# A patch-embedding, state-space and mixture-of-experts layer: Silu as one activation, wide transposes and step-size weights, B and C by sequence, running sums in two products, order rewritten

### What is the reference?

```
h = einsum(patches(x), W) + b + pos                       # 128 images x 196 tokens x 192
n = layernorm(h)                                          # and again inside, with ln_w, ln_b
zxbcdt = xn @ in_proj_w                                   # z 384, xBC 512, dt 6
xBC = silu(causal_conv1d(xBC, conv_w, conv_b))            # 4 taps; x 384, B 64, C 64
dt = softplus(dt + dt_bias);  A = -exp(A_log)
scan over 196 tokens: hs = hs * exp(dt*A) + (dt*x) B;  y = hs . C
y = (y + x*D) * silu(z);  y = y * rsqrt(mean(y*y) + eps) * rms_w
h = h + n + ((y @ out_proj_w) * sigmoid(xn @ gate_w + gate_b)) @ out_w + out_b
m = layernorm(h)
h = h + expert_shared(m) + sum over the 2 best of 3 routed experts of w_e * expert_e(m)
expert(m) = (silu(m @ gate) * (m @ up)) @ down            # 192 -> 384 -> 192
```

### Which lines change?

- Silu becomes one activation of ACT: for z, for the convolution and for the expert tiles 5 to 11 (`TANH_TILES` keeps tanh for tiles 0 to 4). The DVE products of `silu` and `gate_z`, and of `expert_gate` for tiles 5 to 11, are gone, as are the buffers zb, zt and convt. Silu is in another activation table than exp and tanh, so the compiled program holds 30 table loads on ACT where it held 1: four in each full turn. Factors of one half move into other constants.
- B and C are written by sequence into the partition halves, each [128, 196]: four activations of 64x196 for one of 128x392 and two DVE products. `g0` makes the products of both sequences, each with a contraction over 64 partitions; `g1` has no matmul of its own.
- The transposes of `ta/tb` and `t2a/t2b` are all 128 wide (the rows have 64 columns of padding), and the step-size products take 128 columns of weights for 98.
- The running sums are two products for three.
- ORDER, PROLOGUE and EPILOGUE are rewritten. At the start `bias` comes behind `embed` and `norm1`.

```diff
+    embed0 embed1 norm1 store cb0 f0 cb1 h0 keep g0 comb0 f1 xn1 g1 h1 w0 w1 f2 xt3 h2 w2 comb1 cb2 f3 xt2 xt1 xt0
+    split h3 f4 comb2 h4 ta tb w3 cb3 f5 d00 dt y0 comb3 y1 soft0 cb4 h5 cb5 w4 soft1 s0 f6 d01 s1 z1 comb4 soft2
...
-OTHER_STEPS = ("s", "glow", "norm", "soft", "conv", "silu", "w", "gate", "split", "store", "base", "sz", "xn", "keep")
+OTHER_STEPS = ("s", "glow", "norm", "soft", "conv", "w", "gate", "split", "store", "base", "xn", "keep")
...
+    wproj@0 piece0@0 embed0@0 piece1@0 piece2@0 piece3@0 embed1@0 norm1@0 bias@0 xn1@0 piece4@0 piece5@0 ta@0 wout@0
+    piece6@0 tb@0 dt@0 split@1 soft0@0 x0@0 soft1@0 z2@0 piece7@0 x1@0 soft2@0 conv0@0 soft3@0 soft4@0 soft5@0 z1@0
...
+TANH_TILES = (0, 1, 2, 3, 4)
...
-        zb, zt = sb("zb", [128, NI, T]), sb("zt", [128, NI, T])
-
-        w1a_raw = zb[:, :, :].rearrange("p k t -> p (k t)")[:, 0:W1_COLS]
-        w1b_raw = zt[:, :, :].rearrange("p k t -> p (k t)")[:, 0:W1_COLS]
+        w1_raw = sb("w1_raw", [128, 2 * W1_COLS])
...
-        bs, cs = sb("bs", [128, T]), sb("cs", [128, T])
+        bs, cs = sb("bs", [128, TOKENS]), sb("cs", [128, TOKENS])
...
-            def tanh_conv(g, k):
+            def silu_conv(g, k):
 
                 act.wait_ge(conv_ready.sem, conv_ready.at(g, k + 1))
-                if silu_ready.any(g, k + 1 - 4):
-                    act.wait_ge(silu_ready.sem, silu_ready.at(g, k + 1 - 4))
-                A(convt[:, k, :, :], conv[:, k, :, :], ACT.Tanh, scale=0.5).then_inc(convt_ready.sem, 1)
+                if k < NI:
+                    if g and k == 0:
+                        act.wait_ge(emptied.sem("y2", g - 1), emptied.at("y2", g - 1))
+                        act.wait_ge(full.sem("xt3", g - 1), full.at("xt3", g - 1))
+                    A(xs[:, k, :].rearrange("p (s t) -> p s t", s=SEQS), conv[:, k, :, :], ACT.Silu).then_inc(silu_ready.sem, 1)
+                    return
+                if g:
+                    act.wait_ge(full.sem("g1", g - 1), full.at("g1", g - 1))
+                else:
+                    act.wait_ge(s_const, CONSTS)
+                for n, dst in enumerate((bs, cs)):
+                    for s in range(SEQS):
+                        ins = A(dst[s * STATE:(s + 1) * STATE, :], conv[n * STATE:(n + 1) * STATE, k, s, :], ACT.Silu)
+                ins.then_inc(silu_ready.sem, 1)
 
             def project_z(g, k):
 
                 u = f"z{k}"
                 act.wait_ge(full.sem(u, g), full.at(u, g))
-                if zs_ready.any(g, k + 1 - NI):
-                    act.wait_ge(zs_ready.sem, zs_ready.at(g, k + 1 - NI))
+                if y2_ready.any(g, k + 1 - NI):
+                    act.wait_ge(y2_ready.sem, y2_ready.at(g, k + 1 - NI))
                 n = PROJ_AT[u]
-                A(zb[:, k, :], mix(u, g)[:, 0:T], ACT.Identity, bias=pbias[:, n:n + 1],
-                  scale=1.0 / WSCALE).then_inc(act_front.mark(), 1)
-                act.wait_ge(act_front.sem, act_front.now())
-                A(zt[:, k, :], zb[:, k, :], ACT.Tanh, scale=0.5).then_inc(emptied.sem(u, g), 1)
+                A(zs[:, k, :], mix(u, g)[:, 0:T], ACT.Silu, bias=pbias[:, n:n + 1],
+                  scale=1.0 / WSCALE).then_inc(emptied.sem(u, g), 1)
 
             def gate_tanh(g, k):
...
+                    if t in TANH_TILES:
+                        A(ft[:, t % 2, c], gate_ps[t % 2][:, c], ACT.Tanh, scale=0.5).then_inc(ft_ready.sem, 1)
+                    else:
+                        A(ft[:, t % 2, c], gate_ps[t % 2][:, c], ACT.Silu).then_inc(ft_ready.sem, 1)
...
-            def silu(g, k):
-
-                dve.wait_ge(convt_ready.sem, convt_ready.at(g, k + 1))
-                dve.wait_ge(conv_ready.sem, conv_ready.at(g, k + 1))
-                t, v = convt[:, k, :, :], conv[:, k, :, :]
-                if k < NI:
-                    if k == 0:
-
-                        if g:
-                            dve.wait_ge(emptied.sem("y2", g - 1), emptied.at("y2", g - 1))
-                        if g:
-                            dve.wait_ge(full.sem("xt3", g - 1), full.at("xt3", g - 1))
-                    V.scalar_tensor_tensor(xs[:, k, :].rearrange("p (s t) -> p s t", s=SEQS), t, 1.0, v, ALU.add,
-                                           ALU.mult).then_inc(silu_ready.sem, 1)
-                else:
-                    if g:
-                        dve.wait_ge(full.sem("g1", g - 1), full.at("g1", g - 1))
-                    for n, dst in enumerate((bs, cs)):
-                        rows = slice(n * STATE, (n + 1) * STATE)
-                        ins = V.scalar_tensor_tensor(dst[0:STATE, :].rearrange("p (s t) -> p s t", s=SEQS), t[rows], 1.0, v[rows],
-                                                     ALU.add, ALU.mult)
-                        if n == 0:
-                            ins.then_inc(dve_front.mark(), 1)
-                        else:
-                            ins.then_inc(silu_ready.sem, 1)
-
...
-            def gate_z(g, k):
-
-                dve.wait_ge(emptied.sem(f"z{k}", g), emptied.at(f"z{k}", g))
-                if y2_ready.any(g, k + 1 - NI):
-                    dve.wait_ge(y2_ready.sem, y2_ready.at(g, k + 1 - NI))
-                V.scalar_tensor_tensor(zs[:, k, :], zt[:, k, :], 1.0, zb[:, k, :], ALU.add, ALU.mult).then_inc(zs_ready.sem, 1)
...
-                if t == FTILES:
+                if t not in TANH_TILES:
...
-                dve.wait_ge(fg_ready.sem, fg_ready.at(g, t + 1))
+                dve.wait_ge(ft_ready.sem, ft_ready.at(g, t + 1))
+                if t in TANH_TILES:
+                    dve.wait_ge(fg_ready.sem, fg_ready.at(g, TANH_TILES.index(t) + 1))
                 dve.wait_ge(up_full.sem, up_full.at(g, t + 1))
                 if flo_ready.any(g, t + 1 - 2):
                     dve.wait_ge(flo_ready.sem, flo_ready.at(g, t + 1 - 2))
                 c = slice(0, late_columns(g))
-                V.tensor_tensor(fh[:, t % 2, c], ft[:, t % 2, c], up_ps[t % 2][:, c], ALU.mult).then_inc(fh_ready.sem, 1)
+                if t in TANH_TILES:
+                    V.scalar_tensor_tensor(fh[:, t % 2, c], ft[:, t % 2, c], 0.5, up_ps[t % 2][:, c], ALU.mult,
+                                           ALU.mult).then_inc(fh_ready.sem, 1)
+                else:
+                    V.tensor_tensor(fh[:, t % 2, c], ft[:, t % 2, c], up_ps[t % 2][:, c], ALU.mult).then_inc(fh_ready.sem, 1)
 
             def down(g, e, s):
...
+                flat = rows1_all if src is rows1 else rows2_all
                 for u, c, width in zip(units, (0, KA), (KA, KB)):
                     if src is rows1:
 
                         t = MAIN - g * REST
-                        nc.tensor.transpose(mix(u, g)[0:width, t:t + RESTS], src[0:RESTS, FULL, c:c + width], ident[0:RESTS, 0:RESTS])
+                        nc.tensor.transpose(mix(u, g)[:, t:t + 128], flat[:, FULL * MODEL + c:FULL * MODEL + c + 128], ident[:, :])
                     for j in range(FULL if src is rows1 else late_tiles(g)):
                         m = ROWS[j]
-                        ins = nc.tensor.transpose(mix(u, g)[0:width, j * 128:j * 128 + m], src[0:m, j, c:c + width],
+                        ins = nc.tensor.transpose(mix(u, g)[:, j * 128:j * 128 + m], flat[0:m, j * MODEL + c:j * MODEL + c + 128],
                                                   ident[0:m, 0:m])
                     ins.then_inc(full.sem(u, g), 1)
 
...
-                    t = slice(j * H, (j + 1) * H)
-                    ins = five_rows(mix(u, g)[0:H, j * HEADS:(j + 1) * HEADS],
+                    t = slice(j * H, j * H + 128)
+                    ins = five_rows(mix(u, g)[:, j * HEADS:(j + 1) * HEADS],
                                     (w1a_hi[:, c], w1a_lo[:, c], w1b_hi[:, c], w1b_lo[:, c]), xa_hi[:, t], xa_lo[:, t], xb_hl[:, t], True)
...
-                out = mix(u, g)[0:H, 0:TILES * HEADS].rearrange("p (s f h) -> p f s h", s=SEQS, f=2)
-                M(out[:, 0], upper[:, :], halves[:, 0], start=True, stop=True, skip_group_check=True)
-                M(out[:, 1], ones[0:H, 0:1].to_broadcast([H, H]), halves[:, 0], start=True, stop=False, skip_group_check=True)
-                M(out[:, 1], upper[:, :], halves[:, 1], start=False, stop=True, skip_group_check=True).then_inc(full.sem(u, g), 1)
+                out = mix(u, g)[0:H, 0:TILES * HEADS]
+                M(out, upper[:, :], dta[:, :, :].rearrange("p j h -> p (j h)"), start=True, stop=False, skip_group_check=True)
+                M(out.rearrange("p (s f h) -> p f s h", s=SEQS, f=2)[:, 1], ones[0:H, 0:1].to_broadcast([H, H]), halves[:, 0], start=False,
+                  stop=True, skip_group_check=True).then_inc(full.sem(u, g), 1)
...
-            def cb_products(g, s):
-
-                u = f"g{s}"
+            def cb_products(g):
+
                 pe.wait_ge(silu_ready.sem, silu_ready.at(g, 4))
-                if emptied.at(u, g) > 1:
-                    pe.wait_ge(emptied.sem(u, g), emptied.at(u, g) - 1)
-                t0 = s * TOKENS
```

(14 more changed lines are left out.)

124 lines of the change are left out of this document (60 added, 64 removed).

### Where does the old version spend its time?

One profiled execution on the slowest core, in us unless ns is written; L12 is line 12 of the kernel. 1 busy time (PEld: TensorE's weight loads), 2 busy tenths in 40 slices (PEclk: granted clock), 3 DMA queues, 4 the chain that ended last, 5 costly groups with the idle time before them and its releaser, 6 DMA issues. The chain is left out here.

```text
span 550.8 us, 12044 instructions; the slowest of 8 cores (544.7 to 550.8 us)
## 1 busy us (share of the span) xinstructions
PE 494.5 (90%) x4272; PEld 359.9 (65%) x4272; DVE 452.1 (82%) x1142; ACT 345.8 (63%) x801; POOL 270.5 (49%) x262
## 2 busy tenths in 40 slices
PE   0857568979999999999999999999999999998995
PEld 0754345756668766777677667866786676765664
DVE  2536788887999989998999899989989999966663
ACT  2027676768855876677766876688566857744331
POOL 8366446414933665256723773275423642562331
PEclk9995887899999999999999999999999999999999
DMA  8662302000000300030003000300010001000100
GB/s 215 211 200 59 116 1 87 23 1 1 1 2 23 109 1 2 2 129 2 1 2 129 2 3 1 130 2 1 1 45 2 2 1 43 3 2 0 52 2 26
DMA packets 7484, 22.52 MB, mean 41 GB/s; under 512 B 960, under 2 KB 1280, under 8 KB 7424
## 3 DMA queue, kind: packets, MB, share of 16 engines
q1 hardware_dynamic: 7424, 21.75, 12.1%
HBM read 16.88 MB, written 2.41 MB: 35 GB/s over the span
## 5 line engine op out<-in xcount | busy, mean ns | idle before, releaser
L602 POOL TENSOR_TENSOR fh_lo<-fh,fh_hi 128x384 f16<-128x384 f32 (+1 forms) x96 | 93.7, 980 | 91.2 <-ACT fh_hi L811 90.7
L1635 PE MATMUL down<-down_hi,fh_hi 128*128 128x192 f16 (+1 forms) x300 | 74.2, 247 | 4.9 <-DVE acc L1287 2.6
L1637 PE MATMUL down<-down_hi,fh_lo 128*128 128x192 f16 (+1 forms) x300 | 73.8, 246 | 0.0
L1636 PE MATMUL down<-down_lo,fh_hi 128*128 128x192 f16 (+1 forms) x300 | 73.8, 246 | 0.0
L1054 DVE SCALAR_TENSOR_TENSOR conv<-xpad,cols,conv 128x392 f32<-128x392 f32 x96 | 69.5, 725 | 4.7 <-ACT conv L679 2.4
L1263 DVE SCALAR_TENSOR_TENSOR ft<-ft,gate 128x384 f32<-128x384 f32 (+1 forms) x96 | 53.4, 557 | 20.2 <-ACT ft L804 19.9
L804 ACT ACTIVATE ft<-gate 128x384 f32<-128x384 f32 (+1 forms) x96 | 47.3, 493 | 32.7 <-PE gate L1619 32.1
L811 ACT ACTIVATE fh_hi<-fh 128x384 f16<-128x384 f32 (+1 forms) x96 | 50.6, 527 | 16.8 <-DVE fh L1273 16.6
L1273 DVE TENSOR_TENSOR fh<-ft,up 128x384 f32<-128x384 f32 (+1 forms) x96 | 53.3, 556 | 0.9
L780 ACT ACTIVATE decay<-mix,ncum 98x196 f32<-98x196 f32 x96 | 41.0, 427 | 16.2 <-PE mix L1498 15.5
L1115 DVE SCALAR_TENSOR_TENSOR wgt<-decay,gm 98x588 f32<-98x588 f32 x48 | 41.4, 876 | 5.0 <-ACT decay L781 4.2
(11 more groups left out here) (293 smaller groups left out, 1611.8 us busy)
## 6 DMA issues: line engine op xcount, KB each, us to landing
patches<-in_patches SPq DMA_DIRECT2D x16, 576.0 KB, 6.3
out<-acc SPq DMA_DIRECT2D x8, 288.0 KB, 2.3
acc<-h SPq DMA_DIRECT2D x7, 288.0 KB, 3.1
ft<-in_experts_gate SPq DMA_DIRECT2D x2, 384.0 KB, 5.6
fh<-in_experts_up SPq DMA_DIRECT2D x2, 384.0 KB, 5.1
conv<-in_tok_w SPq DMA_DIRECT2D x1, 576.0 KB, 5.2
y<-in_out_weights SPq DMA_DIRECT2D x1, 576.0 KB, 13.1
zb<-in_w SPq DMA_DIRECT2D x1, 547.0 KB, 9.9
```

The lines of the kernel that those rows point to most:

```text
L602: gp.tensor_tensor(fh_lo[:, e % 2, k, c], fh[:, (t - 1) % 2, c], fh_hi[:, e % 2, k, c], ALU.subtract).then_inc(flo_ready.sem, 1)
L1635: M(out, hi, down_hi[:, w], start=(k == 0), stop=False, skip_group_check=True)
L1636: M(out, hi, down_lo[:, w], start=False, stop=False, skip_group_check=True)
L1637: ins = M(out, lo, down_hi[:, w], start=False, stop=(k == NF - 1), skip_group_check=True)
```

### What were the times without the change?

| | us |
|---|---|
| median of 3 runs | 551.74 (551.11 to 553.5) |
| the profiled execution, its own time | 552.56 |
| its span, slowest core (core 2) | 550.8 |
| busy in the span: PE, DVE, ACT, POOL | 494.5, 452.1, 345.8, 270.5 |

### What was predicted before the run?

PE was taken to bound full turns, a DVE and ACT chain the early part. Savings of 7 + 8 + 7 + 2 = 24 us from 552.56 gave 528.6 (527.7 from the median), stated as 528, range 512 to 542.

### What happened to the run time?

The kernel now needs 4.1% less time.

Changed kernel: 529.25 us median (528.53 to 529.36, four runs), kernel before 551.49 in the same job, ratio 0.959 with a 95% interval of 0.956 to 0.961. The predicted 528 is 1.25 us off. The profiled execution took 529.15 us (span 527.4, core 1). Against the profiled execution of before its slowest core gains 8.9 us by the first transposes, 6.3 from there to the first store, nothing in the first full turn, 1.6 in each of the other four, and 1.7 in the end. By the median of the eight cores the second of these is 4.7 us.

What follows compares the result with a forecast made beforehand.

Steps and rivals of the forecast that it cites:

- The start: Up to the first transposes at 43.3 us: embedding ahead of bias products and earlier POOL roots save 7 us, bounds 4 to 10.
- The beginning: From 43.3 us to the first store at 176.3: less DVE work, minus table loads, saves 8 us net, bounds 0 to 17.
- A full turn: Store to store, five times: shorter PE products save 1.4 us each, 7 us in all.
- relief of DVE counts nothing beyond that 0.65 us: In a full turn, PE idles only 0.65 of 57.4 us, so less DVE work can gain no more than that.
- 56.75 of 57.40: PE's busy time in a full turn before the change, in us, read as showing that PE bounds the turn.
- DVE 43 to 44 us in a turn: Sign expected in the profile after: DVE's busy time in a full turn, down from 52.7 us.
- ACT's 46: Sign expected in the profile after: ACT busy near 46 us in a full turn, up from 41.3.
- The loads: Four table loads of 1283 ns in a full turn, costed at nothing there because PE has other work meanwhile.
- The slower rival: Throughout the kernel, the 29 added table loads stop PE; fully exposed they cost 37 us, giving 565 us; 8 in 100.
- The end: From 463.5 to 550.8 us: shorter PE products and fewer DVE gate products save 2 us, bounds 0 to 5.
- The rival that the array's edits yield nothing: In full turns, PE's product edits save nothing, so a turn stays at 57.4 or 57.6 us; 535 us, 10 in 100.
- my own case: The whole kernel at the predicted 528 us, with its own range 521 to 534; 43 in 100.

Runs made afterwards that it cites:

- experiment 1: The changed kernel with the bias products moved back ahead of the embedding in the opening list: 536.79 us.
- experiment 2: The changed kernel with the four edits to PE's products undone (step size, transposes, running sums, B and C), new lists and Silu kept: 535.17 us.
- Experiment 9: The changed kernel with seven DVE products of 128x392 a group added, whose results nobody reads: 556.25 us.
- experiment 5: The kernel before with the edits to PE's products alone, and four DVE products for B and C in place of two: 554.29 us.
- experiment 10: The changed kernel with expert tile 5's gate also by tanh and a DVE product, 20 table loads instead of 30: 534.95 us.
- (3): The changed kernel with every expert tile's gate by Silu, 74 table loads instead of 30: 581.93 us.

### Why was the prediction right, and which steps failed?

The sum of 24 us was 23.4 in the profiled executions. That it came out so near is in part luck: the start held, while in the beginning and in the turns other causes than the predicted ones gave about the predicted size. By steps:

- **The start**, 7 us: 8.9. The mechanism held (experiment 1). It was mis-sized because the weight piece came 3.3 us earlier (31.94 to 28.69) and not 1 or 2, so that the roots behind it came 8.4 earlier and not 7. The bias products took 7.5 us (23.45 to 30.9) and not 10.2, behind a PE already at work, and were not what came last.
- **The beginning**, 8 us: 6.3, inside 0 to 17. Two terms were wrong. DVE's busy time fell by 6.7 us and not by 17, though it has 31 instructions fewer, as counted: the rest grew. And the products, put at nothing here, gave 3.6 us (experiment 2). By the median of the cores the whole gain is 4.7 us, so that 1 us is left for DVE's relief, the lists and the loads together (3.4 by the slowest cores), where 8 net had been forecast. Experiment 9 shows that DVE's load is on the path there, but no run separates what the relief gave from what the loads took back.
- **A full turn**, 1.4 us five times, 7 us: 6.5, from 1.6 in four turns and nothing in the first. The prices of the products were near (B.C 0.33 less for 0.3, `ta/tb` 0.40 for 0.37, the step size at 0.58 us for 0.51). The step "relief of DVE counts nothing beyond that 0.65 us" failed, and with it the cause. The lists and the relief give 1.4 us a turn with the old products (57.37 to 55.94, experiment 2), and the products 0.2 on top of it; before the relief they gave nothing (experiment 5, at 1.7 us more work of DVE). DVE's work put back costs 1.3 us (9), which points to the relief for most of the 1.4; what the lists would give alone no run shows. That a turn came out near the forecast 1.4 us is luck.
- **Why 56.75 of 57.40 misled.** PE's rows are longer than the distance to the next start, so a short wait lies under the row ahead of it and counts as busy. In the kernel before:

```profile
282.93 0.33 PE L1345 MATMUL mix<-xb_hl,w1b_lo 128*128 128x392 f16 x1
283.45 0.26 PE L1635 MATMUL down<-down_hi,fh_hi 128*128 128x192 f16 x1 [0.20 <-DVE acc L1287]
```

Such a product is else followed by the next start after 0.17 us. Here 0.52 us pass; the view counts 0.20 as a wait and 0.15 as work. Between this kernel and that of experiment 2, with the same products, PE's busy time falls from 56.75 to 55.73 us. By the distances of starts in their second full turns, the time behind the last product of the projections is 0.42 us less, behind the last of the `up` products 0.31, behind the transposes of rows 0.36. DVE's view by pieces shows less: in the third full turn before, DVE is busy 5.66 of 6 us and 5.77 of 6 in two of the pieces, and all of none.

- **DVE 43 to 44 us in a turn**: 47.8. The count of removed instructions is right (9.2 us), but the rest grew by 4.3: DVE's convolution went from 683 to 734 ns and its weight from 825 to 917, which is 1.2 us of it. In experiment 2 the same work of DVE takes 46.2 us. ACT's 46 was right.
- **The loads**: free in a full turn, shown by experiment 10 for two of the four. Not free in the first one, where a load stands in the chain that PE waits 1.46 us for; PE's waits for ACT were to stay under 0.5 us a turn. The slower rival's mechanism is real: 44 more loads among the decays cost 1.2 us each (3).
- **The end**, 2 us: 1.7.
- The rival that the array's edits yield nothing on the path was given 10 in 100. For the products it was nearer to the truth than my own case; its time of 535 us did not come because DVE's relief took their place.

### What carries over to other kernels?

An engine that is busy 99% of a turn is not shown to be the only bound when another is at 92%. Look at the distances of its starts, since short waits can hide under its rows; test the other engine by adding work that nobody reads. Shorter work on one of two engines can then be worth nothing: here some 1.2 us a turn of shorter products gave nothing before DVE's relief and 0.2 us behind it, while the lists and the relief gave 1.4 without them. A wait of PE can cost more than its length, where the granted clock falls with it. A function of another table set is free only where the list puts it beside its like: with 30 loads the change gains 22 us, with 56 or 74 it loses 29 or 30.
